# Experts' second product as three fp16 products, with its input split into two fp16 parts

### What does this kernel compute?

```python
scores = softmax(xt @ router_w)
expert_weights, expert_idx = top_k(scores, 2)
h = gelu(einsum('td,edf->tef', xt, w1)) * einsum('td,edf->tef', xt, v1)
y = einsum('tef,efd->ted', h, w2)                    # the second product
yk = take_along_axis(y, expert_idx[:, :, None], axis=1)
out = sum(expert_weights[:, :, None] * yk, axis=1) + bias
...
x = layernorm(x + attn0(x)); x = layernorm(x + xattn0(x, ctx)); x = layernorm(x + ffn0(x))
x = layernorm(x + attn1(x)); x = layernorm(x + xattn1(x, ctx)); x = layernorm(x + ffn1(x))
```

### Which lines change?

The second weights are loaded later into the experts' shared buffer, and split once into fp16 high and low parts (ScalarE, then DVE, in step 11). DVE writes the hidden product over `G`; ScalarE copies it to fp16 (`H16` part 0); GpSimd subtracts that from the fp32 value for the low part (`H16` part 1). TensorE makes high x high, high x low weight and low x high weight. Beside that, GpSimd makes the mask parts four steps earlier and SyncE loads them earlier, DVE does the first group work of a step after two more of its calls, and in the last step of an A slot TensorE runs the scores ahead of the second gates and values.

```diff
-                pe.wait_ge(s_h, n * NC + (c + 1))
+                pe.wait_ge(s_hl, n * NC + (c + 1))
+                if n == 0 and c == 0:
+                    pe.wait_ge(s_w2l, 2)
                 if q == 0:
                     reach(pe, s_yw, NE * n + e)
                 for b in range(NB):
-                    last = pe.matmul(pY[:, 128 * b:128 * b + 128], Hh[0:m, c % 4, 128 * b:128 * b + 128],
-                                     w2[0:m, e, q, :], start=(q == 0 and b == 0), stop=(q == 2),
+                    out, tokens = pY[:, 128 * b:128 * b + 128], slice(128 * b, 128 * b + 128)
+                    pe.matmul(out, H16[0:m, 0, c % 4, tokens], w2h[0:m, e, q, :], start=(q == 0 and b == 0), stop=False,
+                              skip_group_check=True)
+                    pe.matmul(out, H16[0:m, 0, c % 4, tokens], w2l[0:m, e, q, :], start=False, stop=False,
+                              skip_group_check=True)
+                    last = pe.matmul(out, H16[0:m, 1, c % 4, tokens], w2h[0:m, e, q, :], start=False, stop=(q == 2),
                                      skip_group_check=True)
                 last.then_inc(s_y2, 1)
...
                 expert_gate(gates, 0)
                 expert_value(alone, 0)
                 if v: values(v)
+                if last and g: scores(g, 0)
                 expert_gate(gates, 1)
                 expert_value(alone, 1)
-                if g: scores(g, 0)
+                if g and not last: scores(g, 0)
...
                 act.wait_ge(s_gate, n * NC + (c + 1))
-                reach(act, s_h, n * NC + c - 3)
+                reach(act, s_hl, n * NC + c - 3)
                 act.activation(G[0:m, c % 4, :], expert_bank("G", n, c)[0:m, :], ACT.Gelu).then_inc(s_gelu, 1)
+
+            def expert_high(unit, x):
...
+                act.wait_ge(s_h, n * NC + (c + 1))
+                reach(act, s_y2, n * NC + c - 3)
+                act.activation(H16[0:m, 0, c % 4, :], G[0:m, c % 4, :], ACT.Copy).then_inc(s_hh, 1)
...
                 if v: back_oT(v)
+                expert_high(alone, 0)
                 expert_gelu(gates, 1)
                 if h: queries_T(h)
...
                 expert_gelu(gates, 3)
+                expert_high(alone, 1)
                 if h: exp(h, 0)
                 if f: front_proj(f)
                 if h: first_exp(h)
+                expert_high(alone, 2)
+                expert_high(joined, 0)
                 misc_product(t, 1)
                 if t + 1 in X:
                     ffn_router(X.index(t + 1))
+                expert_high(joined, 1)
                 if h: exp(h, 1)
+                expert_high(alone, 3)
+                expert_high(joined, 2)
+                expert_high(joined, 3)
...
+            def expert_low(unit, x):
...
+                pool.wait_ge(s_hh, n * NC + (c + 1))
+                pool.tensor_tensor(H16[0:m, 1, c % 4, :], G[0:m, c % 4, :], H16[0:m, 0, c % 4, :], ALU.subtract)\
+                    .then_inc(s_hl, 1)
...
-                    if t == IN["E", n] - 3: mask_parts(n, 0)
-                    if t == IN["E", n] - 1: mask_parts(n, 1)
+                    if t == IN["E", n] - 7: mask_parts(n, 0)
+                    if t == IN["E", n] - 5: mask_parts(n, 1)
...
                 if h: shift(h)
                 if h: first_shift(h, 1)
+                before = None if GATES.get(t - 1) else rest
+                expert_low(before, 2)
+                expert_low(before, 3)
                 ffn_add(VALUES.get(t - 2), 3)
                 if GATES.get(t - 1): ffn_add(rest, 0)
                 misc_first(t)
                 ffn_add(rest, 1)
                 misc_then(t)
+                expert_low(alone, 0)
+                expert_low(alone, 1)
                 ffn_add(alone, 0)
                 if g: first_shift(g, 0)
                 if v and v[0] != "A": back_rstd(v)
                 if f: front_split(f)
+                for x in range(4):
+                    expert_low(vals if gates else None, x)
                 ffn_add(rest, 2)
...
-                reach(dve, s_y2, n * NC + c - 3)
-                dve.tensor_tensor(Hh[0:m, c % 4, :], expert_bank("V", n, c)[0:m, :], G[0:m, c % 4, :], ALU.mult).then_inc(s_h, 1)
+                dve.tensor_tensor(G[0:m, c % 4, :], expert_bank("V", n, c)[0:m, :], G[0:m, c % 4, :], ALU.mult).then_inc(s_h, 1)
...
                 misc_product(t, 0)
-                misc(t, 0)
                 if g: maxima(g, 0)
                 expert_weigh(alone, 0)
                 expert_hidden(alone, 2)
+                misc(t, 0)
```

More of the change, by code:

```diff
@@ L67 @@
 W = [IN["E", n] + 7 for n in range(NG)]
+W2_STEP = 11
 def misc_products():
@@ L207, in decoder @@
         v1h, v1l = sb("v1h", [128, NE, FF], F16), sb("v1l", [128, NE, FF], F16)
-        w2 = sb("w2", [128, NE, 3, 128])
+        w2h, w2l = sb("w2h", [128, NE, 3, 128], F16), sb("w2l", [128, NE, 3, 128], F16)
         conv = sb("conv", [128, 1])
@@ L271, in decoder @@
         ffn_buf = sb("ffn_buf", [128, 10, 512])
-        G, Hh = ffn_buf[:, 0:4], ffn_buf[:, 4:8]
+        G = ffn_buf[:, 0:4]
+        H16 = ffn_buf[:, 4:8].rearrange("p a c -> p (a c)").bitcast(F16).rearrange("p (s a c) -> p s a c", s=2, a=4)
         yw = ffn_buf[:, 8:10].rearrange("p a (b c) -> p a b c", b=NB)
+        w2tmp = ffn_buf[:].rearrange("p a c -> p (a c)")[:, 0:NE * 384].rearrange("p (q e d) -> p q e d", q=3, e=NE)
         wtmp = ffn_buf[:].rearrange("p a c -> p (a c)")[:, 0:NE * FF].rearrange("p (e f) -> p e f", e=NE)
@@ L292, in decoder @@
         s_const = sem("s_const")
-        s_wtmp, s_ffn_w, s_ffn_split = sem("s_wtmp"), sem("s_ffn_w"), sem("s_ffn_split")
+        s_wtmp, s_ffn_w, s_ffn_split, s_w2h, s_w2l = (sem(n) for n in ("s_wtmp", "s_ffn_w", "s_ffn_split", "s_w2h", "s_w2l"))
+        s_hh, s_hl = sem("s_hh"), sem("s_hl")
         s_w = sem("s_w")
@@ L436, in load_E, with load_parts @@
                 sp.dma_start(mask1[:], mask1_d[bass.ds(n * NB, NB)].rearrange("b o t m -> t (b o) m")).then_inc(s_mask1, 16)
+            def load_parts(n):
                 reach(sp, s_mp, 2 * n)
@@ L459, in _ @@
             sp.dma_start(wtmp, w1_d.rearrange("e d f -> d e f")).then_inc(s_wtmp, 16)
[L460 to L465, removed]
             sp.wait_ge(s_setup_pool, 1)
@@ L471, in _ @@
             sp.dma_start(wtmp, v1_d.rearrange("e d f -> d e f")).then_inc(s_wtmp, 16)
+            sp.wait_ge(s_ffn_split, 8)
+            for q, m in ((0, 128), (1, 128), (2, 96)):
+                sp.dma_start(w2tmp[0:m, q], w2_d[:, 128 * q:128 * q + m, :].rearrange("e p d -> p e d")).then_inc(s_ffn_w, 16)
             for t in range(T_END):
@@ L477, in _ @@
                     if n and t == IN["B", n - 1] + 4: load_ctxB(n)
+                    if t == (IN["E", n - 1] - 4 if n else IN["E", 0] - 16): load_parts(n)
                     if t == (IN["E", n - 1] + 5 if n else IN["E", 0] - 8): load_E(n)
@@ L689, in ffn_router @@
                 if n == 0:
-                    pe.wait_ge(s_ffn_w, 16 * 3)
                     pe.wait_ge(s_ffn_split, 8)
@@ L978, in expert_gelu, with out_weights @@
                 act.wait_ge(s_gate, n * NC + (c + 1))
-                reach(act, s_h, n * NC + c - 3)
+                reach(act, s_hl, n * NC + c - 3)
                 act.activation(G[0:m, c % 4, :], expert_bank("G", n, c)[0:m, :], ACT.Gelu).then_inc(s_gelu, 1)
+            def expert_high(unit, x):
+                if unit is None:
+                    return
+                n, c = unit[0], 4 * unit[1] + x
+                m = CH[c][2]
+                act.wait_ge(s_h, n * NC + (c + 1))
+                reach(act, s_y2, n * NC + c - 3)
+                act.activation(H16[0:m, 0, c % 4, :], G[0:m, c % 4, :], ACT.Copy).then_inc(s_hh, 1)
+            def out_weights():
+                act.wait_ge(s_ffn_w, 16 * 3)
+                act.activation(w2h[:, :, 0:2, :].rearrange("p e q d -> p q e d"), w2tmp[:, 0:2], ACT.Copy).then_inc(s_w2h, 1)
+                act.activation(w2h[0:96, :, 2, :], w2tmp[0:96, 2], ACT.Copy).then_inc(s_w2h, 1)
             def agent_xT(misc):
@@ L1016, in step @@
                 first, last = v and v[0] == "A", c and c[0] == "A"
-                gates = GATES.get(t)
+                gates, vals, rest = GATES.get(t), VALUES.get(t), VALUES.get(t - 1)
+                alone, joined = (None, vals) if gates else (vals, None)
+                if t == W2_STEP: out_weights()
                 if g: scores_split(g)
@@ L1461, in expert_hidden, with out_weights @@
                 dve.wait_ge(s_val, n * NC + (c + 1))
-                reach(dve, s_y2, n * NC + c - 3)
-                dve.tensor_tensor(Hh[0:m, c % 4, :], expert_bank("V", n, c)[0:m, :], G[0:m, c % 4, :], ALU.mult).then_inc(s_h, 1)
+                dve.tensor_tensor(G[0:m, c % 4, :], expert_bank("V", n, c)[0:m, :], G[0:m, c % 4, :], ALU.mult).then_inc(s_h, 1)
+            def out_weights():
+                dve.wait_ge(s_w2h, 2)
+                dve.tensor_tensor(w2l[:, :, 0:2, :].rearrange("p e q d -> p q e d"), w2tmp[:, 0:2],
```

(2 more changed lines are left out.)

### Where does the old version spend its time?

The page is one execution under the profiler, slowest core; times in us unless marked ns, Lnnn a source line. Parts: engine busy times, 40 slices in busy tenths (PEclk is TensorE's granted clock), DMA queues, the critical chain, the costliest instruction groups (busy, mean ns, idle before and its releaser), DMA issues. The chain is left out here.

```text
span 1472.9 us, 36133 instructions
## 1 busy us (share of the span) xinstructions
PE 1281.0 (87%) x13710; PEld 873.2 (59%) x13710; DVE 1027.6 (70%) x2536; ACT 772.2 (52%) x1428; POOL 676.1 (46%) x1243
## 2 busy tenths in 40 slices
PE   4888899989999988998899988998889898998774
PEld 2555566666666655676566655576556566665542
DVE  4676766677687776877788687867778677557363
ACT  2535555645655556655655656655655555434141
POOL 4545334335633366334843376333843644353432
PEclk9989999999999999999999999999999999899575
DMA  5100000100001000010000000010000000100000
GB/s 151 48 15 8 2 15 2 36 8 8 9 2 35 8 1 9 9 36 8 8 9 20 24 2 9 9 36 8 2 8 8 22 2 8 28 2 22 14 7 9
DMA packets 43290, 24.65 MB, mean 17 GB/s; under 512 B 23408, under 2 KB 42992, under 8 KB 43120
## 3 DMA queue, kind: packets, MB, share of 16 engines
q1 hardware_dynamic: 40704, 21.43, 5.6%
q10 hardware_dynamic: 2416, 0.91, 0.3%
HBM read 20.24 MB, written 2.10 MB: 15 GB/s over the span
## 5 line engine op out<-in xcount | busy, mean ns | idle before, releaser
L930 ACT ACTIVATE P<-pR 120x512 f32<-120x512 f32 (+1 forms) x384 | 208.4, 594 | 233.4 <-PE pR L601 232.9
L1300 DVE TENSOR_REDUCE smax<-sc 128x8 f32<-128x960 f32 (+1 forms) x192 | 224.8, 1171 | 3.8 <-DVE dcol L1493 0.2
L706 PE MATMUL pY<-w,ffn_buf 128*128 128x128 f32 (+1 forms) x1536 | 210.3, 280 | 12.4 <-DVE ffn_buf L1451 12.3
L1290 DVE TENSOR_TENSOR sc<-pR,mask 128x480 f32<-128x480 f32 x256 | 155.5, 648 | 77.1 <-issue 40.4
L706 PEld LDWEIGHTS pY<-w,ffn_buf 128*128 128x128 f32 (+1 forms) x1536 | 188.6, 191 | 25.4 <-issue 18.0
L1123 POOL TENSOR_TENSOR rstd<-ve,half 128x1 f32<-128x1 f32 x96 | 53.7, 559 | 324.9 <-DVE ve L1375 324.9
L1060 POOL TENSOR_SCALAR split<-qk 128x128 f16<-128x128 f32 (+1 forms) x288 | 89.2, 333 | 166.8 <-ACT vaug L905 110.0
L915 ACT ACTIVATE splitT<-pM 128x1024 f16<-128x1024 f16 x96 | 98.5, 1026 | 72.9 <-PE pM L541 72.8
L1157 POOL TENSOR_TENSOR acc<-acc,ffn_buf 128x512 f32<-128x512 f32 x64 | 81.3, 1271 | 96.1 <-DVE ffn_buf L1451 94.1
L1290 DVE TENSOR_TENSOR sc<-pR,causal 128x512 f32<-128x512 f32 x128 | 82.1, 682 | 55.3 <-PE pR L570 55.3
L1463 DVE TENSOR_TENSOR ffn_buf<-pA,ffn_buf 128x512 f32<-128x512 f32 (+1 forms) x122 | 83.6, 685 | 48.8 <-PE pA L734 38.8
(11 more groups left out here) (265 smaller groups left out, 2886.3 us busy)
## 6 DMA issues: line engine op xcount, KB each, us to landing
mask_twice<-in_mask SPq DMA_DIRECT2D x32, 120.0 KB, 3.1
x0T<-in_xT SPq DMA_DIRECT2D x8, 256.0 KB, 2.9
x<-in_x SPq DMA_DIRECT2D x8, 256.0 KB, 2.8
out<-yout SPq DMA_DIRECT2D x8, 256.0 KB, 2.6
ctxBT<-in_ctxT SPq DMA_DIRECT2D x8, 240.0 KB, 2.8
ctxET<-in_ctxT SPq DMA_DIRECT2D x8, 240.0 KB, 3.2
mask<-in_mask SPq DMA_DIRECT2D x8, 240.0 KB, 2.9
ffn_buf<-in_w SPq DMA_DIRECT2D x1, 1408.0 KB, 8.2
```

Of the source, the lines that this page charges most:

```text
L706: last = pe.matmul(pY[:, 128 * b:128 * b + 128], Hh[0:m, c % 4, 128 * b:128 * b + 128], w2[0:m, e, q, :], start=(q == 0 and b == 0), stop= ...
L930: act.activation(P[0:mw(st), j, :, :], bank_of("T", k, j)[0:mw(st), :].rearrange("p (g c) -> p g c", g=NQ), ACT.Exp).then_inc(s_exp, 1)
L1290: dve.tensor_tensor(sc[:, j, :, 0:m], bank_of("S", k, j)[:, 0:NQ * m].rearrange("p (g c) -> p g c", g=NQ), mask.unsqueeze(1).to_broadcast( ...
L1300: dve.tensor_reduce(smax[:, u % 2, js, :], sc[:, js, :, 0:mw(st)], AX.X, ALU.max).then_inc(s_max, 1)
```

### How fast was the old version?

| | before |
|---|---|
| measured, median of 3 | 1470.4 us (1462.21 to 1478.28) |
| profiled execution, its own time | 1474.74 us |
| its span | 1472.9 us |
| busy: TensorE / DVE / ScalarE / GpSimd | 87% / 70% / 52% / 46% |
| mean granted TensorE clock | 0.952 |

### Faster or slower?

Change in run time: +6.0%.

The changed kernel takes 1558.6 us (median of 4 runs, 1552.4 to 1566.4) against 1474.3 us for the kernel before beside it. The ratio is 1.0603, 95% interval 1.051 to 1.0697: 6% slower. It is formed from the means of the fast runs, without the one run of the kernel before at 1486.2 us that counts as slow, and so differs a little from the ratio of the medians. The profiled execution has a span of 1550.6 us, 78 us more than before.

The account below looks back on a forecast made before the run. The prediction took TensorE, 87% busy, to bound the kernel: about 40 us saved at most, 20 to 25 us taken back by waits over 48 steps, giving 1452 us, between 1422 and 1484 us.

Parts of the forecast that it names:

- The size of the saving: Experts' second product: twelve fp16 products replace four fp32 ones, saving 0.21 us a chunk, about 40 us of TensorE at most.
- The step that failed first: TensorE, busy 87% of the span, bounds the kernel where the change acts, while the other engines have room.
- The second step that failed: Added copies and subtractions take some 115 us of ScalarE and 190 us of GpSimd, both of which have the room.
- The third: Path from hidden tile to second product: about 0.7 us of waiting results, mostly covered by the later wait on DVE's yo.
- a way to slower: GpSimd's other work delays the first low part: TensorE waits 1.5 us or more in 48 steps; over 1% slower had 0.18.

Follow-up runs that it names:

- the products alone: Changed kernel without the hidden tile's split: DVE writes the hidden product as fp16, TensorE takes it for all three products; 1476.3 us, ratio 1.0023.
- the split beside the path: Changed kernel with all copies and subtractions kept but unread by TensorE, which takes DVE's fp16 tile for all three products; 1520.5 us, ratio 1.0331.

### Why was the prediction wrong?

The main cause of the 84 us is GpSimd's subtraction for the low part, 192 times 1.16 us on an engine that works in order and whose other work TensorE needs in every step. With the subtraction alone left out (ScalarE's copy, the fp16 products and the changes of order all kept) the kernel took 1484.1 us instead of 1558.6 us: 74.5 us of the loss go with it. The forecast set 20 to 25 us for the whole split against 40 us won. The split cost 82 us (1558.6 us against 1476.3 us with the products alone), and the 40 us did not show (1476.3 us against 1472.5 us for the kernel before beside it).

Below, the experts' stretch runs from the first to the last of their second products. TensorE's work is its busy time there at full clock, and the loss to the lower clock is half of its busy time at 1.2 GHz, an estimate.

- **The size of the saving was near.** The forecast had twelve fp16 products at 0.84 us in place of 1.06 us, some 40 us of TensorE's time in all. A set took 0.83 us, and TensorE's work in the experts' stretch fell from 1038 to 988 us, to within 2 us in every kernel with fp16 products.
- **The step that failed first: that TensorE, busy 87%, sets the time, so that less work there is less time.** With the products alone, without any split, the kernel took 1476.3 us, a ratio of 1.0023 (0.9989 to 1.0057) to the kernel before. A kernel with the same changes of order and still fp32 products took 1464.8 us. Between these two, in the experts' stretch, TensorE's work was 47 us less, its idle time 23 us more and its loss to the lower clock 14 us more, which left 10 us that the end of the run took back. In one step read line by line the length was 12.28 us against 12.27 us, and TensorE's waits for two of DVE's results, a scaled attention output and masked scores, were 0.21 and 0.23 us longer, the saving of one product each. In the mean of the 32 steps with values alone, 0.45 of 0.52 us saved went into idle time. The forecast had even read the first of these waits, and used it only to cover a loss. The lower clock took about as much as the waits: over ten runs of each kernel the mean granted clock was 0.925 to 0.933 with the products alone and 0.949 to 0.961 with fp32 products. By the medians, with the lower level at half, that is some 200 us at the lower level against 120 us, or up to 40 us lost, an estimate.
- **The second step that failed: that ScalarE and GpSimd "have the room", so that their 115 and 190 us cost only the delay on the path.** The durations were near (0.63 us a copy, 1.16 us a subtraction, estimated at 0.6 and 1.0 us). The copy cost 8 us (18 us within the experts' stretch). But with all copies and subtractions run beside the path, where TensorE read nothing of them, the kernel still took 1520.5 us, 36 us above the kernel without the subtraction. Cutting 66 of those subtractions to one column gave 18 of the 36 us back. GpSimd's share of 46% busy was no room for them: it works in order, and TensorE waits for its split and shift work in the same step.
- **The third: about 0.7 us of waiting results in a step, mostly covered by a later wait.** TensorE waited 42.7 us for the low part, up to 5.8 us at once. In the kind of step that the forecast used, the high part was ready at 750.01 us and the subtraction started at 752.72 us, behind two operations of group work of 1.26 us each, and TensorE stood 3.21 us. The forecast had GpSimd free at 712.0 us in the kernel before and left these two out, though its trace has them there, from 711.94 to 714.56 us. With them the same sum gives 3.2 us in place of 0.7 us. Taking TensorE's need for the split away was worth 38 us (1558.6 to 1520.5 us). Yet a shorter wait there did not shorten the kernel: with the low part put first in GpSimd's order the wait fell to 20.0 us and the time stayed at 1552.8 us, with the waits for GpSimd's split and for DVE's masked scores 10.5 and 19.3 us longer.
- **The clock was not in the sum.** In the step just told, the set after the wait ran at 1.2 GHz and took 1.46 us in place of 0.83 us. Over the experts' stretch the loss to the lower clock rose from 19 to 74 us, which is more than the products saved. The forecast also named a way to slower, GpSimd's order with 1.5 us of waiting in each of 48 steps, 70 us lost against 40 us won and a time of about 1500 us. It was the right engine, but its 70 us come near the measured 76 us of added idle time in part by luck: the wait that it named was 42.7 us, in 33 waits, and the rest stood elsewhere. What the products won was taken back by the clock.

The Trainium skill says in "PSUM — Partial Sum Buffer", section "Engine vs sequencer instructions", that the queues of ScalarE, VectorE and GpSimd are strict FIFO. The trace agrees: the subtraction's input was ready at 750.01 us, and it started at 752.72 us, when the work ahead of it had ended. The Trainium skill's "GPSIMD Engine Reference", section "3.1 Elementwise — side-by-side cycle accounting", has 4497 ns for an add of two operands over 2048 fp32 elements; a quarter of that, 1.12 us, is an estimate for 512. The trace has 1.16 us.

What stays open: how the 36 us of the split beside the path divide between GpSimd's time itself and its waiting, in order, for ScalarE's copies, beyond the 18 us that 66 subtractions gave back. Nor was it tried what holds the steps of the kernel before at their length once TensorE has less to do, beyond the two results of DVE named above, or why the products alone were granted the lower clock for longer in all ten runs. Against the same order with fp32 products, the products alone gained 10 us in the experts' stretch and lost 12 us after it, where the work is the same; there the profiled execution was 81 us at the lower clock, against 45 us. The fp16 products do not decide this: that last part was 133.9 us long in the kernel before, with 81 us at the lower clock, and 124.0 us in the kernel without the subtraction, with 45 us. So some 10 us of a difference between two of these kernels can lie in that part.

### What carries over to other kernels?

When TensorE's idle gaps end on another engine's result, a shorter product can simply make the next gap longer, as it did here in the steps with values alone: before counting a saving, look at the first wait behind it. An in-order engine at half load is not free for new work if its old work is needed within the step; count the delay of everything queued behind the new operation, and not only the new operation's own path. And price a new wait on TensorE with the clock that it may cost, here 55 us beside 76 us of added idle time.

### What did the runs show of the hardware?

A wait of the same length is followed by the lower clock in one run and not in another. In the same step, the kernel without the subtraction and the kernel with the split run beside the path both have a wait of 1.33 us for ScalarE's `oT` (an attention output that it has copied). First TensorE without the subtraction:

```profile
650.55 0.62 PE L546 MATMUL pM<-ident,split 128*128 128x128 f16 x8
...
655.60 0.66 PE L629 MATMUL pO<-ident,oT 128*128 128x128 f32 x4 [1.33 <-ACT oT L965]
...
657.59 0.38 PE L732 MATMUL pB<-gTl,w1h 128*96 128x512 f16 x1
...
664.42 0.61 PE L546 MATMUL pM<-ident,split 128*128 128x128 f16 x8
```

Then with the split beside the path:

```profile
654.91 0.62 PE L546 MATMUL pM<-ident,split 128*128 128x128 f16 x8
...
659.96 0.66 PE L629 MATMUL pO<-ident,oT 128*128 128x128 f32 x4 [1.33 <-ACT oT L965]
...
662.53 0.63 PE L732 MATMUL pB<-gTl,w1h 128*96 128x512 f16 x1
...
670.54 0.62 PE L546 MATMUL pM<-ident,split 128*128 128x128 f16 x8
```

The first stays at full clock (0.38 us for a product of 512 columns) and its step is 13.87 us long; the second falls to the lower level (0.63 us) and its step takes 15.63 us. TensorE is idle for 1.70 us of either step, so the 1.76 us between them are the clock's. Why the clock fell in one and not in the other is not shown. Twelve fp16 products of 128 columns, each with a weight load of its own, start 55 ns apart in the changed kernel (742.49 to 743.10 us over eleven intervals): the loads do not show.
